# Cross attention of a decoder layer: read-out of the second attended values and the fourth rotation moved in the queues of ScalarE and VectorE

**Profile.** One profiled execution on the slowest core, in us unless ns is written; L12 is line 12 of the kernel. 1 busy time (PEld: TensorE's weight loads), 2 busy tenths in 40 slices (PEclk: granted clock), 3 DMA queues, 4 the chain that ended last, 5 costly groups with the idle time before them and its releaser, 6 DMA issues.

```text
span 852.2 us, 14080 instructions
## 1 busy us (share of the span) xinstructions
PE 732.4 (86%) x5022; PEld 590.0 (69%) x5024; DVE 600.3 (70%) x984; ACT 364.2 (43%) x950; POOL 527.1 (62%) x470
## 2 busy tenths in 40 slices
PE   5669896679598998989898898989889898988683
PEld 5558795567476776878677686867768686776561
DVE  6896879885584766657575665757676575766887
ACT  4577787543342335244233523423342342333322
POOL 4764657756593749458565945856594586557235
PEclk9989999889898999999999999999999999999786
DMA  8000000013212010201201020120102010000002
GB/s 303 2 0 2 2 1 24 20 57 112 80 58 75 1 50 0 74 0 49 74 0 49 0 74 0 49 72 2 49 0 74 0 49 12 0 25 2 1 3 96
DMA packets 9518, 32.80 MB, mean 38 GB/s; under 512 B 1296, under 2 KB 1424, under 8 KB 7056
## 3 DMA queue, kind: packets, MB, share of 16 engines
q1 hardware_dynamic: 9104, 31.37, 10.6%
q0 software_dynamic: 384, 1.05, 0.4%
HBM read 30.32 MB, written 2.10 MB: 38 GB/s over the span
## 4 chain that ended last, share of the span: by engine, by line
PE 43%; POOL 19%; DVE 19%; issue 10%; ACT 5%; DMA 2%; SPq 0%; POOLq 0%; DVEq 0%; ACTq 0%
PE bank L338 11%; PE bank L340 10%; PE bank L339 10%; PE bank L536 5%; POOL rot_sb L1072 4%; POOL q2l_sb L957 4%; POOL rope_s_sb L957 3%; DVE o2l_sb L1306 2%; ACT o2h_sb L674 2%; POOL xn_sb L957 2%; DVE vdl_sb L1296 2%; PE bank L455 2%; DVE pT1l_sb L1362 1%; POOL wql_sb L957 1%; POOL rest_sb L957 1%
## 5 line engine op out<-in xcount | busy, mean ns | idle before, releaser
L338 PE MATMUL bank<-woh_sb,o2h_sb 128*128 128x512 f32 x256 | 110.3, 431 | 41.1 <-DVE o2l_sb L1306 41.1
L338 PE MATMUL bank<-xTh_sb,wqh_sb 128*128 128x512 f32 (+1 forms) x320 | 122.5, 383 | 1.7 <-DVE xn_sb L1282 1.0
L340 PE MATMUL bank<-xTh_sb,wql_sb 128*128 128x512 f32 (+1 forms) x320 | 119.3, 373 | 0.0
L339 PE MATMUL bank<-xTl_sb,wqh_sb 128*128 128x512 f32 (+1 forms) x320 | 119.2, 372 | 0.0
L339 PE MATMUL bank<-wol_sb,o2h_sb 128*128 128x512 f32 x256 | 104.8, 409 | 0.0
L340 PE MATMUL bank<-woh_sb,o2l_sb 128*128 128x512 f32 x256 | 104.6, 409 | 0.0
L1312 DVE TENSOR_TENSOR x_sb<-x_sb,bank 128x512 f32<-128x512 f32 x64 | 43.8, 684 | 69.1 <-PE bank L340 68.7
L338 PEld LDWEIGHTS bank<-woh_sb,o2h_sb 128*128 128x128 f32 x256 | 50.6, 198 | 60.0 <-issue 42.2
L1095 POOL TENSOR_TENSOR s_sb<-s_sb,rs_sb 128x512 f32<-128x512 f32 x30 | 30.7, 1046 | 94.0 <-DVE rs_sb L1418 94.0
L1306 DVE TENSOR_TENSOR o2l_sb<-both,o2h_sb 128x1024 fp32r<-128x1024 f32 x32 | 39.2, 1224 | 59.3 <-ACT o2h_sb L674 59.2
L1277 DVE TENSOR_TENSOR rot_sb<-bank,cos_sb 128x512 f32<-128x512 f32 x80 | 55.1, 689 | 30.4 <-PE bank L340 21.4
(11 more groups left out here) (222 smaller groups left out, 2359.4 us busy)
## 6 DMA issues: line engine op xcount, KB each, us to landing
wq_raw_sb<-wq SPq DMA_DIRECT2D x9, 1024.0 KB, 7.1
wo_raw_sb<-wo SPq DMA_DIRECT2D x8, 1024.0 KB, 4.7
wv_raw_sb<-wv SPq DMA_DIRECT2D x9, 256.0 KB, 2.7
wk_raw_sb<-wk SPq DMA_DIRECT2D x9, 256.0 KB, 2.9
x_sb<-x SPq DMA_DIRECT2D x8, 256.0 KB, 7.7
wq_raw_sb<-ctxT SPq DMA_DIRECT2D x2, 1024.0 KB, 5.0
out<-x_sb SPq DMA_DIRECT2D x8, 256.0 KB, 2.0
s_sb<-mask SPq DMA_DIRECT2D x4, 128.0 KB, 5.1
```

The costliest lines, as they stand in the source:

```text
L338: nc.tensor.matmul(o, lhs[0], rhs[0], start=first, stop=False)
L339: nc.tensor.matmul(o, lhs[0], rhs[1], start=False, stop=False)
L340: return nc.tensor.matmul(o, lhs[1], rhs[0], start=False, stop=last)
```

**Old kernel.**

| what | value |
|---|---|
| time, median of 3 | 853.53 us (853.15 to 854.04) |
| the profiled execution | 854.07 us, span 852.2 us |
| mean granted TensorE clock | 0.952 |
| TensorE matmul busy | 732.4 us (86%) |
| VectorE busy | 600.3 us (70%) |
| ScalarE busy | 364.2 us (43%) |
| GpSimd busy | 527.1 us (62%) |
| a step with `hf` = 0: third output product starts, scores start | 600.84, 606.98 us |
| the step after it (`hf` = 1): third output product starts | 638.20 us |

**Reference program.**

```python
q = (query @ Wq).reshape(nb, q_len, H, D).transpose(0, 2, 1, 3)
k = (key @ Wk).reshape(nb, q_len, KVH, D).transpose(0, 2, 1, 3)
v = (value @ Wv).reshape(nb, q_len, KVH, D).transpose(0, 2, 1, 3)
q = q * cos + _rotate_half(q) * sin
k = k * cos + _rotate_half(k) * sin
scores = jnp.einsum('bhqd,bhkd->bhqk', q, jnp.repeat(k, GROUPS, axis=1)) / jnp.sqrt(jnp.float32(D))
scores = jnp.where(mask == 0, jnp.float32(-1000000000.0), scores)
attn = jax.nn.softmax(scores, axis=-1)
x = jnp.einsum('bhqk,bhkd->bhqd', attn, jnp.repeat(v, GROUPS, axis=1))
return x.transpose(0, 2, 1, 3).reshape(nb, q_len, H * D) @ Wo
```

**Modification.** On ScalarE the read-out of the second attended values goes from behind the third middle part to ahead of the fourth query's high part. On VectorE the products of the fourth rotation (n = 3) go ahead of the first low part of the attended values; its sum stays behind that low part.

```diff
@@ ScalarE, step2
                 next_piece(3)
                 query(3)
                 middle(i, hf, 2)
+                if not first:
+                    out_hi2(i - 1, 1)
                 query(4)
                 middle(i, hf, 3)
-                if not first:
-                    out_hi2(i - 1, 1)
                 middle(i, hf, 4)
@@ VectorE, step2
                 def turn(n):
                     multiply(a2, i, hf, n, cos, [sin[0:64], sin[64:128]])
-                    if n > 2:
-                        combine(a2, i, hf, n)
...
                     probs_lo(i - 1, 0)
                     probs_lo(i - 1, 1)
+                turn(3)
                 lo(0)
-                turn(3)
+                combine(a2, i, hf, 3)
                 turn(4)
+                combine(a2, i, hf, 4)
                 add(0)
                 lo(1)
```

**Forecast.** The prediction took TensorE, nearly always busy in the cross attention but for one hole a step, as the bound: 15 steps times about 2.4 us is 36 us, 853.5 - 36 = 817.5 us, range 812 to 828 us.

**Effect.** Run time went down by 4.1%.

The kernel takes 818.69 us (median of 4, 817.89 to 819.38) in place of 853.66 us (median of 4 runs beside it): ratio 0.959, 95% interval 0.9574 to 0.9607, 35 us less. The profiled execution took 819.38 us, its span is 817.5 us (before: 852.2 us).

The account below looks back on a forecast made before the run.

Parts of the forecast that it names:

- The hole is made by the order of ScalarE's queue and is on the path that sets the end: Cross attention, before the third output product: TensorE waits 2.55 us a step because of order, not work; faster 0.93.
- 15 steps times about 2.4 us are 36 us: Cross attention: 15 steps hold about 38 us of wait; about 2.4 us a step goes, 36 us in sum.
- In the step without weight pieces VectorE's low part ends about when TensorE runs out of work: VectorE's low part of the second attended values ends near 598.05, TensorE's work runs out at 598.49.
- The sums of the fourth and fifth rotation: On VectorE in the step shown: the fifth rotation's products end near 595.4, its sum near 596.1.
- The fourth query's high part: On ScalarE, behind the moved read-out: it waits for its sum anyway and isn't later than before.
- The fourth rotation fits into VectorE's idle time ahead of the first low part: On VectorE: its three products, about 2.1 us, fit into 2.11 us of idle time.
- The rest of 0.2 to 0.4 us: Wait for the second low part left over in a step with weight pieces: 0.2 to 0.4 us.
- The granted clock: room for a slightly lower one: The range 812 to 828 us leaves room for a slightly lower granted clock; no size of its own given.
- The last low part of the queries doesn't become the next bound: Ahead of the scores: it ends at 640.6, scores move from 644.3 to about 641.7, about 1 us left.
- the feared way to 860 us: Early read-out stalls ScalarE's queue, query parts reach the scores about 1 us late, the hole only moves; slower 0.04.

**Why the prediction was right in time and direction, and where its steps missed.**

The main cause of the measured outcome: in the kernel before, ScalarE read the second attended values out of PSUM 2.95 us after they were complete (up to 3.4 us in every other step), since its queue had a query's high part and a middle part ahead of them that waited for other engines. TensorE idled 2.35 to 2.8 us for it in each of the 8 steps between 450 and 750 us, and 2.35 to 3.2 us in the 7 others. With the read-out moved alone the kernel took 816.3 us (854.5 us before beside it); with VectorE's new order alone 851.8 us; with both, and the low part then put behind one more addition so that TensorE idles 1.99 us there again, 851.7 us.

ScalarE's two instructions ahead of the read-out, in a step of the kernel before in which the values were complete at 595.50 us:

```profile
596.88 0.63 ACT L674 ACTIVATE q2h_sb<-rot_sb 128x512 bf16<-128x512 f32 x1 [1.83 <-DVE rot_sb L1289]
597.91 0.63 ACT L674 ACTIVATE q2m_sb<-rope_s_sb 128x512 bf16<-128x512 f32 x1 [0.40 <-POOL rope_s_sb L957]
```

Two kinds of steps take turns: with weight pieces (hf = 1, where ScalarE and GpSimd also split the next group's query, key and value weights) and without (hf = 0).

- *The hole is made by the order of ScalarE's queue and is on the path that sets the end.* Right. TensorE's total wait for these low parts went from 41.1 to 13.7 us, and putting a hole back cost 33 us. The Trainium skill, "PSUM — Partial Sum Buffer", section "Engine vs sequencer instructions", says that the queues of ScalarE, VectorE and GpSimd are strictly first in, first out. The trace agrees: the values were ready from 595.50 us, and ScalarE, idle until 596.88 us for VectorE's sum and 0.40 us more for GpSimd's remainder, read them out at 598.45 us.
- *15 steps times about 2.4 us are 36 us.* The total fits (35 us measured) by two errors that cancel, so its closeness is luck. The hole closed by 27.4 us, 1.8 us a step, and 6.9 us came from TensorE's shorter busy time, which the sum did not have.
- *In the step without weight pieces VectorE's low part ends about when TensorE runs out of work.* Missed by 0.80 us. The sums of the fourth and fifth rotation were put at about 0.7 us each, as they ran before (0.69 and 0.78 us); they took 1.37 and 1.38 us, because they now ran beside GpSimd's subtractions, and GpSimd's remainder, on which the fifth rotation waits, took 1.62 us in place of 1.17. The fourth query's high part, which was to be no later than before, started 0.45 us later for the same reason, counted from the moment the second attended values were complete; that cost nothing, as the scores had room.
- *The fourth rotation fits into VectorE's idle time ahead of the first low part.* Missed in the steps with weight pieces: its first product needs GpSimd's remainder of two rotations before, and there that came 1.06 us after VectorE was free. TensorE idles 0.68 us ahead of the first output product there. The rest of 0.2 to 0.4 us forecast for the second low part of these steps was 0. So moving the fourth rotation was not needed to free VectorE: the read-out alone left holes of 0.34 and 0.73 us in the two kinds of steps, less in sum than the 0.80 and 0.68 us with both halves.
- *The granted clock: room for a slightly lower one.* The wrong side. In five steps of the kernel before, TensorE's granted clock was 0.50 for some 3 to 7 us around the end of the hole; with the holes down to 0.8 us (1.16 us in the first step), none of that is left until the end of the cross attention.
- *The last low part of the queries doesn't become the next bound.* Right: it ended 1.8 us ahead of the scores in the tighter kind of step, 2.7 us in the other. So the hole did not move there, which was the feared way to 860 us.

**What to carry to other kernels.**

On an engine that works in order, an instruction whose input is ready and whose result the busiest engine waits for goes ahead of instructions whose inputs come later. Look at when the input was complete and at when the instruction started: that difference, if the rest of the chain can follow, bounds what a move can take off the wait. A second move that is to "make room" on another engine should be tried apart from the first, as it was not needed here; and check for each instruction moved into idle time what it waits for, and what runs on GpSimd at that moment. A hole in TensorE's work may cost more than its length, as the clock may fall behind it: compare the busy time of the same matmuls before and after.

**What the runs showed of the hardware.**

With holes of 1.99 to 3.2 us in otherwise dense work, TensorE's granted clock fell to 0.50 (1.2 GHz) at some holes and not at others of the same length. With the second low part put behind one more addition, TensorE had four holes of 1.99 us in a row, ending at 483.9, 520.6, 559.7 and 596.4 us: behind the second and the fourth the clock fell to 0.50, behind the first and the third it stayed at 1.00. With VectorE's new order alone, four of eight holes of 2.2 to 2.3 us brought the fall, and none of seven holes of 1.66 to 1.70 us did. A step of the kernel before with such a fall took 38.67 us from scores to scores, where that kind of step took 37.36 us without. What decides whether a hole brings the fall was not tried.

VectorE's sum of two operands in SBUF and GpSimd's operations slow each other. Alone the sum took 0.69 us; beside a running GpSimd operation up to 1.38 us. Between 300 and 700 us, in the kernel before and in the kernel after, each sum that took longer than 0.69 us ended 0.53 to 0.56 us after the GpSimd operation that ran as it started, however long that one still had to run; a subtraction of GpSimd that started during such a sum ended 1.02 to 1.16 us after the sum and took 1.61 to 1.75 us in place of 1.17 to 1.3. The groups of these sums within the cross attention, kernel before, then after:

```profile
L1289 DVE TENSOR_TENSOR rot_sb<-rot_sb,rope_s_sb 128x512 f32<-128x512 f32 x15 | 13.6, 907 | 1.0 <-DVE rope_s_sb L1282 0.5
L1289 DVE TENSOR_TENSOR rot_sb<-rot_sb,rest_sb 128x512 f32<-128x512 f32 x15 | 11.6, 777 | 0.6
```

```profile
L1289 DVE TENSOR_TENSOR rot_sb<-rot_sb,rope_s_sb 128x512 f32<-128x512 f32 x15 | 17.2, 1148 | 0.0
L1289 DVE TENSOR_TENSOR rot_sb<-rot_sb,rest_sb 128x512 f32<-128x512 f32 x15 | 15.9, 1063 | 0.6
```

The same 30 sums cost 7.9 us more after the change; with the read-out moved alone their means were 899 and 779 ns, as before. The VectorE instructions with an operand in PSUM beside them (0.69 us) didn't change. The Trainium skill, "SBUF — State Buffer", section "SBUF: two separate sides", says that VectorE, in an instruction with two SBUF inputs, and GpSimd, in one that reads SBUF, share a port pair that the one that starts first holds for its whole instruction while the other waits. The ends of the sums, always about 0.55 us behind the GpSimd operation, and GpSimd's 1.62 us in place of 1.17 us agree with that.
